# Cross-attention heads on halves of the partitions, with maxima scores on quarters of TensorE's array

**Profiler page.** The page is one execution under the profiler, slowest core; times in us unless marked ns, Lnnn a source line. Parts: engine busy times, 40 slices in busy tenths (PEclk is TensorE's granted clock), DMA queues, the critical chain, the costliest instruction groups (busy, mean ns, idle before and its releaser), DMA issues.

```text
span 1048.3 us, 26897 instructions
## 1 busy us (share of the span) xinstructions
PE 884.3 (84%) x10592; PEld 671.5 (64%) x10592; DVE 563.4 (54%) x1214; ACT 489.5 (47%) x742; POOL 284.8 (27%) x228
## 2 busy tenths in 40 slices
PE   6988665779999999999999998867558888874998
PEld 4777552246666666666666777755347677863588
DVE  2445525526565656566656436555565577334535
ACT  3477435136666666666666664533220321230232
POOL 3033301223344433333334001012222354330000
PEclk9999885569999999999999999986868999995999
DMA  8000007756888888888787161000000000000000
GB/s 296 5 0 0 1 7 161 133 117 138 169 166 175 170 162 181 163 172 169 163 171 147 32 202 39 1 20 1 0 1 1 2 0 0 0 2 21 0 2 18
DMA packets 71731, 84.02 MB, mean 80 GB/s; under 512 B 4732, under 2 KB 65156, under 8 KB 71684
## 3 DMA queue, kind: packets, MB, share of 16 engines
q1 hardware_dynamic: 71686, 83.39, 36.2%
HBM read 64.46 MB, written 18.91 MB: 80 GB/s over the span
## 4 chain that ended last, share of the span: by engine, by line
PE 44%; issue 17%; DMA 16%; DVE 8%; ACT 6%; POOL 6%; SPq 3%; POOLq 0%; DVEq 0%; ACTq 0%
PE ps L227 42%; DMA k_parts<-arena 10%; DMA arena<-k_parts 4%; SPq L373 3%; ACT arena L927 2%; PE ps L430 2%; DVE arena L1619 1%; POOL arena L1285 1%; ACT QS L945 1%; POOL sm L1248 1%; DVE XN L1521 1%; POOL rstd L281 1%; DMA X<-in_x 1%; POOL arena L300 1%; POOL arena L296 1%
## 5 line engine op out<-in xcount | busy, mean ns | idle before, releaser
L227 PE MATMUL ps<-arena 125*32 125x112 f32 (+8 forms) x6832 | 390.9, 267 | 37.3 <-ACT arena L927 12.2
L227 PEld LDWEIGHTS ps<-arena 125*32 125x32 f32 (+4 forms) x6832 | 298.7, 138 | 135.9 <-issue 106.3
L1360 DVE TENSOR_REDUCE arena<-ps 112x1 f32<-112x500 f32 x384 | 242.7, 674 | 173.3 <-PE ps L227 173.3
L927 ACT ACTIVATE arena<-ps 128x1024 f32<-128x1024 f32 (+8 forms) x165 | 115.9, 713 | 296.1 <-PE ps L227 183.7
L1039 ACT ACTIVATE arena<-ps 125x896 f32<-125x896 f32 x192 | 176.0, 917 | 43.4 <-PE ps L227 42.5
L227 PE MATMUL ps<-arena,QS 96*112 96x500 bf16 x384 | 127.3, 407 | 10.9 <-DMA arena<-k_parts 7.1
L227 PEld LDWEIGHTS ps<-QS,arena 97*125 97x125 bf16 x1536 | 111.7, 139 | 38.4 <-issue 35.1
L227 PE MATMUL ps<-QS,arena 97*125 (+1 forms) x1536 | 126.0, 225 | 0.7 <-ACT QS L927 0.7
L296 POOL TENSOR_TENSOR arena<-arena 128x500 f32<-128x500 f32 x45 | 51.2, 1137 | 263.7 <-ACT arena L1020 263.7
L430 PE MATMUL ps<-CT,arena 128*128 128x128 f32 x352 | 56.8, 306 | 64.6 <-DVE arena L1561 12.3
L430 PEld LDWEIGHTS ps<-CT,arena 128*128 128x128 f32 x352 | 43.4, 155 | 72.7 <-DVE arena L1561 14.1
(11 more groups left out here) (152 smaller groups left out, 806.4 us busy)
## 6 DMA issues: line engine op xcount, KB each, us to landing
k_parts<-arena SPq DMA_DIRECT2D x48, 375.0 KB, 6.1
arena<-k_parts SPq DMA_DIRECT2D x48, 375.0 KB, 5.1
arena<-in_ctx_t SPq DMA_DIRECT2D x16, 750.0 KB, 4.7
arena<-k_parts SPq DMA_DIRECT2D x48, 250.0 KB, 5.7
arena<-k_parts SPq DMA_DIRECT2D x48, 125.0 KB, 5.8
arena<-in_l_w SPq DMA_DIRECT2D x1, 2048.0 KB, 13.4
FW<-in_f_w SPq DMA_DIRECT2D x1, 1024.0 KB, 6.5
arena<-in_a_wq SPq DMA_DIRECT2D x1, 512.0 KB, 5.1
```

Source lines behind the costliest of these rows:

```text
L227: return nc.tensor.matmul(o, lhsT, rhs, start=start, stop=stop, **kw)
L927: return nc.scalar.activation(dst, src, ACT.Copy, **kw)
L1360: nc.vector.tensor_reduce(MX[0:XQ, q % XG, q // XG:q // XG + 1], ps[0:XQ, 5 + q % 2, 0:KC], AX.X, ALU.max)\
```

**Old kernel.**

| | before |
|---|---|
| time, median of 3 | 1046.48 us (1046.28 to 1049.9) |
| profiled execution, its own time | 1050.18 us |
| its span | 1048.3 us |
| PE busy | 884.3 us (84%) |
| DVE busy | 563.4 us (54%) |
| ACT busy | 489.5 us (47%) |
| POOL busy | 284.8 us (27%) |

**Computes.**

```python
def _L0_xattn_ref(Q, K, V, W_q, b_q, W_k, b_k, W_v, b_v, W_o, b_o):
    # D_MODEL = 128, NUM_HEADS = 16, D_K = 8
    q = _split_heads(Q @ W_q.T + b_q)
    k = _split_heads(K @ W_k.T + b_k)
    v = _split_heads(V @ W_v.T + b_v)
    scores = jnp.einsum('bhqd,bhkd->bhqk', q, k) / jnp.sqrt(jnp.float32(D_K))
    probs = jax.nn.softmax(scores, axis=-1)
    ctx = jnp.einsum('bhqk,bhkd->bhqd', probs, v)
    ...
    return ctx @ W_o.T + b_o

x = x + _L0_xattn_ref(_layernorm(x, axis=-1), ctx_1024, ctx_1024, ...)   # x (16, 56, 128), ctx (16, 1500, 128)
```

**Modification.** Each head gets its own half of the partitions: heads of one parity on rows 0 to 56, of the other on rows 64 to 120, with the shift row at 32 and 96, so that `QS` needs no zero blocks. A step computes its scores by 16 matmuls of 57 rows and 56 columns in place of 8 of 97 rows and 112 columns. The maxima scores are four matmuls of 57 rows and 64 columns on the four quarters of the array, one group a step, written to both banks 5 and 6; VectorE reduces both banks in one instruction, and the next group waits for it. The shift row is made for a whole batch at once. A stack of a third is loaded in six transfers, and its parts are stored in two. ScalarE makes only the full-precision keys, and GpSimd (VectorE for batch 0) makes the first bf16 part too. `WQS` is assembled on chip by GpSimd, with a small table `QT` that twelve small transfers fill. The Python loop `for p in range(PAIRS - 1)` replaces TensorE's hardware loop. The core of the diff:

```diff
-K_RUNS = (3, 2, 1)
+K_RUNS = (3, 1, 2)
 STACK = len(K_PART) * 2 * XD
-SHIFT = STACK
+ROWS = 64 + 6 * XD + 1
+SHIFT = 32
+PIECES = ((0, 0, 3), (5, 24, 1), (3, 33, 2))
...
-        QS = sb("QS", [SHIFT + 1, B, XG, XQ], bf16)
+        QS = sb("QS", [ROWS, B, XG, HALF], bf16)
+        QT = sb("QT", [128, XG + 2])
...
-        PX = [take(XG, XQ) for _ in range(2)]
-        MX, CM, CB = take(XG, THIRDS), take(XG), take(XG, dt=bf16)
+        PX = [take(2, XG, S) for _ in range(2)]
+        MX, CM, CB = take(XG // 2, 2, THIRDS), take(XG), take(XG, dt=bf16)
...
+            outs = (cross_out0, cross_out1, cross_out2)
             engine.wait_ge(cross_kf, at)
             if not (isinstance(at, int) and at == 1):
                 engine.wait_ge(cross_k3, at - 1)
+            if not (isinstance(b, int) and b == 0):
+                engine.wait_ge(outs[n], 32 * b)
+            apart(engine)
+            ops.tensor_copy(kp[:, n, 0, :], kf[:, n, :]).then_inc(cross_k1, 1)
+            engine.wait_ge(cross_k1, at)
             ops.tensor_tensor(kr, kf[:, n, :], kp[:, n, 0, :], ALU.subtract).then_inc(cross_r1, 1)
             ops.tensor_tensor(kp[:, n, 1, :], kf[:, n, :], kp[:, n, 0, :], ALU.subtract).then_inc(cross_k2, 1)
...
-                sp.dma_start(k_scratch[u, :, :, lo:lo + KC].rearrange("c p n -> p c n"), kp[:, n])\
-                    .then_inc(outs[n], 16)
+                for h in (0, 1):
+                    sp.dma_start(k_scratch[u, h, :, :, lo:lo + KC].rearrange("c p n -> p c n"), kp[HALF * h:HALF * (h + 1), n])\
+                        .then_inc(outs[n], 16)
...
             def stack_third(b, u, n, first=False):
                 lo = n * KC
-                sp.wait_ge(outs[n], 16 * (b + 1))
+                sp.wait_ge(outs[n], 32 * (b + 1))
+                if first and b:
+                    sp.wait_ge(ins_[n], 16 * 2 * len(PIECES) * b)
                 apart(sp)
                 if not first:
                     sp.wait_ge(cross_scores, KT * (b - 2) + 4 * (n + 1))
                     apart(sp)
-                at = 0
-                for run in K_RUNS:
-                    rows_ = 2 * XD * run
-                    sp.dma_start(KS[u][at:at + rows_, :, lo:lo + KC],
-                                 k_scratch[u, 0:run, :, lo:lo + KC].rearrange("c (r g) n -> (c r) g n", g=XG))\
-                        .then_inc(ins_[n], 16)
-                    at += rows_
+                for h in (0, 1):
+                    for piece, at, run in PIECES:
+                        sp.dma_start(KS[u][HALF * h + at:HALF * h + at + XD * run, :, lo:lo + KC],
+                                     k_scratch[u, h, 0:run, :, lo:lo + KC].rearrange("c (r g) n -> (c r) g n", g=XG))\
+                            .then_inc(ins_[n], 16)
...
             def first_scores(b, u, q):
 
-                n, h = q // XG, q % XG
-                if h == 0:
-                    pe.wait_ge(ins_[n], 16 * len(K_RUNS) * (b + 1))
-                if not (isinstance(b, int) and b == 0 and q < 2):
-                    pe.wait_ge(cross_top, THIRDS * XG * b + q - 1)
-                mm(ps[0:XQ, 5 + q % 2, 0:KC], QS[0:STACK, b, h, :], KS[u][0:STACK, h, n * KC:(n + 1) * KC])\
-                    .then_inc(cross_smax, 1)
-
-            def shift_row(b, half):
-
-                if half == 0:
-                    pe.wait_ge(cross_negated, b + 1)
-                else:
-                    pe.wait_ge(cross_shifted, 2 * b + 1)
-                for h in range(XG // 2):
-                    g = XG // 2 * half + h
-                    ins = mm(ps[SHIFT:SHIFT + 1, 7, h * XQ:(h + 1) * XQ], CB[0:XQ, g:g + 1], identb[0:XQ, 0:XQ])
+                n, pair = q // (XG // 2), q % (XG // 2)
+                if pair == 0:
+                    pe.wait_ge(ins_[n], 16 * 2 * len(PIECES) * (b + 1))
+                if not (isinstance(b, int) and b == 0 and q == 0):
+                    pe.wait_ge(cross_top, GROUPS * b + q)
+                for h in (0, 1):
+                    lo = HALF * h
+                    for c in (0, 1):
+                        ins = mm(ps[HALF * c:HALF * (c + 1), 5 + h, 0:KC], QS[lo:lo + ROWS - HALF, b, 2 * pair + c, :],
+                                 KS[u][lo:lo + ROWS - HALF, 2 * pair + c, n * KC:(n + 1) * KC])
+                ins.then_inc(cross_smax, 1)
+
+            def shift_row(b):
+
+                pe.wait_ge(cross_negated, b + 1)
+                for h in (0, 1):
+                    at = HALF * h + SHIFT
+                    for pair in range(XG // 2):
+                        ins = mm(ps[at:at + 1, 7, pair * TILE:(pair + 1) * TILE], CB[:, 2 * pair + h:2 * pair + h + 1], identb[:, :])
                 ins.then_inc(cross_shift, 1)
 
             def scores(b, u, kt):
 
                 if kt == 0:
-                    pe.wait_ge(cross_shifted, 2 * b + 2)
-                for h in range(XG):
-                    ins = mm(ps[0:KN, 2 * (kt % 2) + h // 4, (h % 4) * XQ:(h % 4 + 1) * XQ],
-                             KS[u][0:SHIFT + 1, h, kt * KN:(kt + 1) * KN], QS[0:SHIFT + 1, b, h, :])
+                    pe.wait_ge(cross_shifted, b + 1)
+                for g in range(XG):
+                    for h in (0, 1):
+                        lo = HALF * h
+                        ins = mm(ps[0:KN, 2 * (kt % 2) + h, g * S:(g + 1) * S],
+                                 KS[u][lo:lo + ROWS - HALF, g, kt * KN:(kt + 1) * KN], QS[lo:lo + ROWS - HALF, b, g, 0:S])
                 ins.then_inc(cross_scores, 1)
...
-                    for ahead, q in first_items(kt):
-                        if next_too if ahead == 1 else second_too:
-                            first_scores(b + ahead, (u + ahead) % 2, q)
+                    ahead, q = first_item(kt)
+                    if next_too if ahead == 1 else second_too:
+                        first_scores(b + ahead, (u + ahead) % 2, q)
...
-            with pe.Fori(0, PAIRS - 1) as p:
+            for p in range(PAIRS - 1):
                 cross(p, 0)
                 cross(p, 1)
...
             def stacks(i):
                 for u in (0, 1):
                     act.wait_ge(attn_r2, 2 * i + u + 1)
-                    for b in (0, 1):
-                        for h in (0, 1):
-                            ins = nc.scalar.activation(QS[0:STACK, 4 * i + 2 * u + b, :, h * S:(h + 1) * S],
-                                                       qf[0:STACK, u, :, HALF * b:HALF * b + S], ACT.Copy,
-                                                       scale=CT[0:STACK, C_BLK + h:C_BLK + h + 1])
-                    ins.then_inc(attn_qstack, 1)
+                    copy(QS[0:ROWS, bass.ds(4 * i + 2 * u, 2), :, :],
+                         qf[0:ROWS, u].rearrange("p g (b n) -> p b g n", b=2)).then_inc(attn_qstack, 1)
...
                 bias = PC[:, P_BK:P_BK + 1]
                 if not (isinstance(b, int) and b == 0):
-                    act.wait_ge((cross_out0, cross_out1, cross_out2)[n], 16 * b)
-                nc.scalar.activation(kp[:, n, 0, :], ps[:, 7, 0:KC], ACT.Identity, bias=bias)
+                    act.wait_ge(cross_k3, THIRDS * (b - 1) + n + 1)
                 nc.scalar.activation(kf[:, n, :], ps[:, 7, 0:KC], ACT.Identity, bias=bias).then_inc(cross_kf, 1)
...
-                nc.scalar.activation(PX[kt % 2][0:KN].rearrange("p (a h) q -> p a (h q)", a=2),
-                                     ps[0:KN, 2 * (kt % 2):2 * (kt % 2) + 2, 0:4 * XQ],
+                nc.scalar.activation(PX[kt % 2][0:KN].rearrange("p a h q -> p a (h q)"),
+                                     ps[0:KN, 2 * (kt % 2):2 * (kt % 2) + 2, 0:XG * S],
                                      ACT.Exp, scale=XD ** -0.5).then_inc(cross_probs, 1)
...
             def maximum(b, q):
-                dve.wait_ge(cross_smax, THIRDS * XG * b + q + 1)
-                nc.vector.tensor_reduce(MX[0:XQ, q % XG, q // XG:q // XG + 1], ps[0:XQ, 5 + q % 2, 0:KC], AX.X, ALU.max)\
-                    .then_inc(cross_top, 1)
+                n, pair = q // (XG // 2), q % (XG // 2)
+                dve.wait_ge(cross_smax, GROUPS * b + q + 1)
+                nc.vector.tensor_reduce(MX[:, pair, :, n], ps[:, 5:7, 0:KC], AX.X, ALU.max).then_inc(cross_top, 1)
```

More of the change, by code:

```diff
@@ L124, in decoder_kernel @@
         WQ, WK, WV, WO = take(INNER), take(INNER), take(2, 8 * DH), take(8, D)
-        WQS = take(XG, STACK)
+        WQS = take(XG, 2, HALF)
         work = place[0]
@@ L132, in decoder_kernel @@
         qf = take(2, XG, TILE)
-        q1, q2 = take(2, XG, TILE, dt=bf16), take(2, XG, TILE, dt=bf16)
+        q1 = take(2, XG, TILE, dt=bf16)
+        q2_at = place[0]
+        q2 = take(2, XG, TILE, dt=bf16)
         attn_end = place[0]
+        place[0] = q2_at
+        WQ_IN = take(XG, len(K_PART), 2, XD)
+        assert place[0] <= attn_end
         place[0] = work
@@ L194, in decoder_kernel @@
             "proj sum x1 normed2 xT2 xnT2 stack qf q1 r1 q2 r2 qstack")
-        (cross_cleared, cross_ctx0, cross_ctx1, cross_k_proj, cross_kf, cross_r1, cross_k2, cross_k3, cross_out0,
```

(84 more changed lines are left out.)

35 lines of the change are left out of this document (19 added, 16 removed).

**Forecast.** The prediction took SyncE's chain of stack, store and landing to cancel TensorE's gain in the loop. From 1046 us it added 3 for refilled batches and 6 ahead of the loop, less 2 in self-attention: 1053 us, range 1028 to 1085.

**Outcome.** The kernel now needs 9.9% more time.

The changed kernel took 1160.41 us (median of 4 runs, 1145.19 to 1166.99) against 1046.42 us. Ratios in this document compare only runs within 1.5% of the fastest of their kernel, the others counting as slow: for the changed kernel 1145.19 and 1157.5 us, with a mean of 1151.3 us, against 1047.3 us, which is a ratio of 1.0994 with a 95% interval of 1.0887 to 1.1101. It is slower by a tenth.

The account below looks back on a forecast made before the run.

Parts of the forecast that it names:

- the sum for SyncE: SyncE's chain in the loop: about 7 us more issues a batch, 6 hidden or covered; fourteen refilled batches lose 3 us.
- a gap: In SyncE's chain: 1.4 us ahead of the store, within one third's 8.47 us, taken to cover part of the new issues.
- beyond 1080 us: SyncE's chain in the loop: the time the kernel would take if the added issues were fully exposed; no chance of its own.
- TensorE's gain of 15 us: Cross-attention loop: plain steps grow 0.1 us, six with projections shrink 0.2, about 1 us a batch; SyncE's chain takes it back.
- The smaller terms: Outside the loop: six thirds ahead of it lose 6 us with the extra copy; shorter ScalarE work in self-attention returns 2 us.

**Why the prediction was wrong.**

The prediction was 1053 us, 1028 to 1085, with slower as the likeliest case. The direction and the place, SyncE's chain, were right. The size was not: the changed kernel took 1160 us.

**The main cause.** The change cuts each third of a key stack, which SyncE loads from DRAM, into six transfers in place of three, and its store into two. SyncE works in series: it issues the stack, issues the next store, waits for it to land in DRAM, and issues the next stack. That chain went from 8.53 to 10.55 us a third, and 41 thirds make 83 of the 95 us that the loop lost. With these transfers put alone into the kernel before, its matmuls untouched, it took 1146.5 us against 1051.5, a ratio of 1.090 (1.0855 to 1.0949) beside 1.099 (1.0887 to 1.1101) for the whole change. With the old three transfers put under the new matmuls, in a kernel that leaves the right arrangement of the key rows out, the time fell to 1057 us in one run and to 1082 to 1089 us in three.

**The step that failed** was the sum for SyncE. The prediction counted 7 us of new issue time a batch, took 6 of them as hidden behind transfers or covered by a gap, and charged 0.2 us a batch. Measured were 10.2 us of new issue time and a loss of 6.1 us a batch. The rows that it had read did not give the share that would be hidden. By its own figures, issues that are not hidden at all cost 14 batches x 7 us, or 98 us; it named them as "beyond 1080 us" and ended its range at 1085.

- The issue time was too small. Six stack issues took 4.4 us (three had taken 1.87), two store issues 1.28 us (one, about 0.4): 3.4 us a third, 10.2 us a batch. A transfer of 24 rows took 0.8 us to issue, one of 8 rows 0.7 and one of 16 rows 0.6.
- Far less was hidden. A batch lost 3 x 2.02 = 6.1 us, so 4.1 of 10.2 us were hidden. The prediction let the stack drain while later issues ran. That largely holds for issues that come behind the stack: eight spare loads of 512 bytes there, 3.7 us of issue a third, cost 38 us in all, which is 0.9 us a third, and the wait for the store to land was 2.5 us where it had been 4.1. It holds far less where the issues are the stack itself: with the split transfers alone that wait was still 3.7 us. The likely reason, which no run isolates, is that the stack's last pieces start later and the store comes behind them.
- The sizes were left out. With six equal transfers of 16 rows the split kernel took 1106 us, with 24, 24, 16, 16, 8 and 8 rows 1146 us. Of the 0.9 us a third between them 0.6 are shorter issue and 0.2 a shorter landing wait. The Trainium skill, in "DMA: Bandwidth & Descriptors", section "Why a DMA increments its semaphore by 16 and not by 1", says that a transfer is spread over the largest number of engines, up to 16, that divides the slowest dimension of both sides; by that, as an estimate, 24 rows would go to 12 engines, 8 rows to 8 and 16 rows to all. The trace agrees as far as it goes: in a third with the uneven transfers (441 to 452 us) the mean busy share of the 16 engines stood at 0.5 to 0.6 for its last 1.4 us, in one with the equal ones (448 to 459 us) it fell from 0.9 to nothing within about 0.5 us. No run here shows single engines.

**TensorE's gain of 15 us, which the prediction let SyncE's chain take back, was not there to begin with.** The prediction took 0.25 us for the four maxima matmuls and 0.5 us for the sixteen half scores; at the full clock they took 0.33 and 0.57 us. It let plain steps grow by 0.1 us and steps with a projection shrink by 0.2, which makes 0.6 us a batch and so under 10 us in all. In the steps read, the plain one shrank by 0.06 us, and those with values and keys grew by 0.02 and 0.24 us, the last of them mostly because its maxima wait 0.21 us for the reduction of both banks (1.20 us, as estimated). With the old transfers and the new matmuls no run was below 1057 us, against 1047.5 us.

**The clock was not in the prediction.** After waits of 1.4 to 1.7 us for a stack the granted clock fell from 1.0 to 0.5 and stayed there for 27 and 37 us of full work. The mean of 205 to 705 us was 0.80, before 0.97. With the split transfers under the old matmuls it was 0.86, so a good part of the fall comes with the waits. The fall is mostly a companion and not the pace: with every maxima group issued twice, 63 us more work for TensorE, the mean was 0.88, and the kernel took 1148 and 1162 us, as long as without. With the old transfers under the new matmuls the run of 1057 us had a mean clock of 0.918, those of 1082 to 1089 us 0.88 to 0.89; what makes this clock differ between runs stays open.

**The smaller terms had the right sign, and one its size by luck.** Self-attention's part ended 6 us earlier (2 predicted). From there to the first scores it took 5 us longer (6 predicted, for the transfers and copies ahead of the loop). But the first projected keys were back as a stack as soon as before (18.0 us from the projection to the first maxima, 17.8 before). The 5 us lie in the maxima scores that follow: a group of them starts every 1.94 us, with a wait of 1.3 us for VectorE's reduction of both banks, where a pair started every 1.44 us before.

**Still open:** the share of the matmuls in the whole loss. The split transfers alone cost 95 us, the matmuls alone about 10 us in the run of 1057 us, and both together 104 us (1151.3 against 1047.3): the two parts add up, but the second rests on one run. By the medians they are 95, 36 and 114 us. And a change of order alone did not help: with two stores issued ahead SyncE no longer was the pace, but twelve stack issues then came in a row, TensorE waited up to 4.6 us for them, and the kernel took 1140 to 1186 us.

**What to carry to other kernels.**

Where one queue issues, waits for a landing and issues again, add its issue times and landing waits into a cycle and set it beside the compute engine's: where the two are nearly equal, further transfers cost time even if they move next to nothing (here 38 us for eight loads of 512 bytes a third). A layout that helps the matmuls has to be judged by the number and the row counts of the transfers that it needs; here six equal transfers of 16 rows cost 54 us and the same bytes in 24, 16 and 8 rows 95 us. Work saved on an engine that then waits for a queue buys nothing: here 63 us of work more on TensorE left the time as it was.

**What the runs showed of the hardware.**

- An issue on SyncE's queue takes time of its own even where it moves next to nothing: 0.47 us for 512 bytes, 0.6 to 0.8 us for pieces of a stack. The Trainium skill, in "DMA: Bandwidth & Descriptors", section "Issuing engines are not separate DMA queues", calls the time to initiate a transfer usually small beside the transfer. For a single one this agrees (0.64 us for a store that lands 3.9 us after its issue), but eight issues in series were 5.7 of a third's 10.55 us.
- Full busy time did not bring the clock back at once: with the new matmuls TensorE worked without a gap at the half clock from 219 to 246 us, after a pause of 11.2 us, while the old matmuls, after one of 9.5 us, had the full clock back within 9 us of their start at 217.5 us.
- At the full clock four matmuls of 49x64 on the quarters of the array, 500 columns each, took 0.33 us together, where two of 96x112, 500 columns each, took 0.52 us. Sixteen half scores (49x125, 56 columns) took 0.57 us, where eight of 97x125 with 112 columns took 0.45 us.
